# Scan addends of a selective state-space mixer: scaled copies turned back, or matmuls with a diagonal of B

## The diff under test

`wT` (128x512 for each state and sequence) goes. In its place ScalarE writes `b_diag`, the identity matrix scaled by B per partition, 128x128 for each state and sequence. TensorE computes each 128x128 square of an addend as a float32 matmul with the square of `dtuT` as weights and `b_diag` as the moving operand, where it turned a square of `wT` with the identity. ScalarE's first write of a group no longer waits for `dtuT`; TensorE does, once per group. Order, leads and numbers of buffers are the same.

```diff
--- before.py
+++ after.py
@@ -192,7 +192,7 @@
 
         at[0] = front_at
         dtuT = carve(2, GT, DI)
-        wT = carve(WSL, GT, DI)
+        b_diag = carve(WSL, GT, P)
         decay_all = carve(ASL, GW)
         turn_sb = carve(ND, GW)
         h_arena = carve(GW)
@@ -258,7 +258,7 @@
         names = """ids_in weights_in setup_done ids_clean rows_clear columns_clear a_bounded a_exp a_neg var1_ready rstd1_ready
             var2_ready rstd2_ready xn_ready xnT_ready in_ready step_ready conv_started conv_done
             xconv_ready zgate_ready proj_ready c_stored step_read step_logged dt_ready dt2_ready
-            c_kept b_turned bT_ready dtu_turned dtuT_ready wT_ready dbt_ready
+            c_kept b_turned bT_ready dtu_turned dtuT_ready b_diag_ready dbt_ready
             pool_turns dve_turns act_turns dtu_ready decay_ready scan_ready g_ready
             g_used y01_out y23_out yT_ready skip_added yg_ready mix_ready h2_ready var3_ready rstd3_ready
             x2_ready x2_stored h2_stored x2_turned x2T_ready logits_ready logits_read mixer_done shifted
@@ -658,13 +658,10 @@
 
             def with_b(w):
                 q, j = w // GT, w % GT
-                g = q // NS
                 if j == 0 and q >= WSL:
                     act.wait_ge(s["dbt_ready"], ND * (q - WSL + 1))
-                if q % NS == 0:
-                    act.wait_ge(s["dtuT_ready"], g * GT + (GT if g == 0 else j + 1))
-                nc.scalar.activation(wT[:, q % WSL, j, :], dtuT[:, g % 2, j, :], ACT.Copy,
-                                     scale=bT[:, j, q:q + 1]).then_inc(s["wT_ready"], 1)
+                nc.scalar.activation(b_diag[:, q % WSL, j, :], ident[:, :], ACT.Copy,
+                                     scale=bT[:, j, q:q + 1]).then_inc(s["b_diag_ready"], 1)
 
             def decay_of(u):
                 g, n, d = u // STEP_TILES, u // ND % NS, u % ND
@@ -1195,12 +1192,14 @@
 
             def turn_back(u):
                 q, d = u // ND, u % ND
-                pe.wait_ge(s["wT_ready"], GT * q + GT)
+                pe.wait_ge(s["b_diag_ready"], GT * q + GT)
+                if u % STEP_TILES == 0:
+                    pe.wait_ge(s["dtuT_ready"], q // NS * GT + GT)
                 if u >= DSL:
                     pe.wait_ge(s["scan_ready"], u - DSL + 1)
                 for j in range(GT):
-                    ins = nc.tensor.transpose(dbt_ps[u % DSL][:, bass.ts(j, P)], wT[:, q % WSL, j, bass.ts(d, P)],
-                                              ident[:, :])
+                    ins = mm(dbt_ps[u % DSL][:, bass.ts(j, P)], dtuT[:, q // NS % 2, j, bass.ts(d, P)],
+                             b_diag[:, q % WSL, j, :])
                 ins.then_inc(s["dbt_ready"], 1)
 
             def y_add(u):
```

## The computation

```
dt      = softplus(einsum('blr,dr->bld', dt, W_dt) + b_dt)      # [16, 128, 512]
deltaA  = exp(dt[..., None] * A)                                # 16 states per channel
deltaBu = dt[..., None] * Bm[:, :, None, :] * xconv[..., None]  # the addend of the scan
h[t]    = deltaA[t] * h[t-1] + deltaBu[t]                       # along each sequence
y       = einsum('bldn,bln->bld', h, Cm) + xconv * Dskip
```

## Baseline

| | |
|---|---|
| median of three runs | 977.9 us |
| profiled execution: its own time, its span | 975.2 us, 973.2 us |
| scan stage, first to last `turn_back` | 191.3 to 569.5 us |
| window 170 to 600 us: PE, PEld, DVE, ACT, POOL busy | 330.57, 287.29, 372.92, 331.69, 347.73 us |
| mean granted clock in that window | 0.91 of 2.4 GHz |
| PE, turns into addends (L1202) / into y (L1215, three lines) | 165.9 us / 82.0 + 41.7 + 40.9 us |
| PE, work of a group beside its units, all four groups: turns of y, output projection, logits, turns of x2 | 11.1, 35.4, 9.4, 6.0 us |
| PE, turns of dtu of groups 1 to 3 | 7.5 us |

### Its profile

The page is one execution under the profiler, slowest core; times in us unless marked ns, Lnnn a source line. Parts: engine busy times, 40 slices in busy tenths (PEclk is TensorE's granted clock), DMA queues, the critical chain, the costliest instruction groups (busy, mean ns, idle before and its releaser), DMA issues. The chain is left out here.

```text
span 973.2 us, 14008 instructions
## 1 busy us (share of the span) xinstructions
PE 769.4 (79%) x4034; PEld 568.4 (58%) x4035; DVE 616.0 (63%) x994; ACT 506.4 (52%) x836; POOL 517.9 (53%) x422
## 2 busy tenths in 40 slices
PE   0787793288777888789777866379999999999993
PEld 0333341277666786678667745346767766666662
DVE  2847853599889978997999972923333333333331
ACT  0265776399986799679967940022222222222220
POOL 4406435499986899679978960013333333333331
PEclk9998795599999899989999996579999999999997
DMA  5100000111111215121421502646111111111213
GB/s 121 30 16 2 0 2 1 43 44 55 45 44 44 81 40 165 52 70 55 139 84 56 163 1 73 273 143 170 32 32 32 32 32 32 32 32 32 32 28 103
DMA packets 37803, 59.99 MB, mean 62 GB/s; under 512 B 7216, under 2 KB 25136, under 8 KB 37472
## 3 DMA queue, kind: packets, MB, share of 16 engines
q1 hardware_dynamic: 29504, 47.13, 15.0%
q0 software_dynamic: 8256, 12.33, 7.6%
HBM read 49.87 MB, written 11.67 MB: 63 GB/s over the span
## 5 line engine op out<-in xcount | busy, mean ns | idle before, releaser
L666 ACT ACTIVATE arena<-arena 128x512 f32<-128x512 f32 x256 | 181.4, 711 | 56.3 <-PE bank L1202 54.3
L1202 PE MATMUL bank<-ident,arena 128*128 128x128 f32 x1024 | 165.9, 288 | 47.5 <-ACT arena L666 19.2
L672 ACT ACTIVATE arena<-arena 128x508 f32<-128x508 f32 x256 | 180.1, 706 | 11.1 <-DVE arena L875 11.1
L536 POOL DMA_INDIRECT sums<-yt,to_u x39 | 61.9, 1587 | 203.3 <-DVE from_u L1066 99.9
L1202 PEld LDWEIGHTS bank<-ident,arena 128*128 128x128 f32 x1024 | 123.8, 148 | 67.9 <-ACT arena L666 36.0
L890 DVE TENSOR_TENSOR_SCAN hT<-arena,bank 128x512 f32<-128x512 f32 x128 | 152.9, 1208 | 10.4 <-PE bank L1202 5.5
L1118 PE MATMUL bank<-arena,xT 128*128 x312 | 143.5, 604 | 1.1 <-SPq L402 0.7
L1118 PE MATMUL bank<-arena,hT 128*128 x624 | 141.2, 379 | 1.0 <-DVE hT L1079 1.0
L1118 PEld LDWEIGHTS bank<-arena,hT 128*128 128x128 f32 x624 | 115.6, 190 | 15.8 <-issue 1.7
L728 ACT ACTIVATE hact<-bank 128x512 f32<-128x512 f32 x78 | 46.6, 597 | 140.6 <-DVE bank L1073 140.6
L1073 DVE TENSOR_TENSOR bank<-bank,arena 128x512 f32<-128x512 f32 x78 | 54.5, 699 | 84.1 <-PE bank L1118 84.1
(11 more groups left out here) (168 smaller groups left out, 1078.5 us busy)
## 6 DMA issues: line engine op xcount, KB each, us to landing
c_bc<-c_rows SPq DMA_DIRECT2D x64, 256.0 KB, 3.2
arena<-in_w SPq DMA_DIRECT2D x16, 1024.0 KB, 5.9
arena<-in_b SPq DMA_DIRECT2D x1, 4096.0 KB, 17.9
sums<-h_res SPq DMA_DIRECT2D x4, 512.0 KB, 4.4
expert_in<-arena SPq DMA_DIRECT2D x4, 512.0 KB, 5.7
arena<-in_w_in SPq DMA_DIRECT2D x1, 1024.0 KB, 5.2
h_res<-in_b SPq DMA_DIRECT2D x1, 1024.0 KB, 8.6
xt<-expert_in,from_u POOLq DMA_INDIRECT x39, 2.8
```

The source lines that it names most:

```text
L536: nc.gpsimd.indirect_dma_start(out=sum_dram, out_offset=bass.IndirectOffsetOnAxis(ap=to_u[k][:, :], axis=0), in_=yt[:, k, :], in_offset=No ...
L666: nc.scalar.activation(wT[:, q % WSL, j, :], dtuT[:, g % 2, j, :], ACT.Copy, scale=bT[:, j, q:q + 1]).then_inc(s["wT_ready"], 1)
L672: nc.scalar.activation(seqs(decay[u % ASL])[:, :, 1:L], seqs(dt_sb[:, g, d, :])[:, :, 1:L], ACT.Exp, scale=a_sb[:, d, n:n + 1]).then_inc(s ...
L1202: ins = nc.tensor.transpose(dbt_ps[u % DSL][:, bass.ts(j, P)], wT[:, q % WSL, j, bass.ts(d, P)], ident[:, :])
```

## Timing with the edit

The edit cost 2.3% of the run time.

The changed kernel takes 999.09 us (median of four runs, 998.37 to 1001.81) against 979.17 us for the kernel before in the same session: a ratio of 1.0228, 95% interval 1.0181 to 1.0275. It is slower: the medians lie 19.9 us apart, the ratio makes it some 22 us, and the interval leaves 18 to 27 us, since the kernel before scatters by 6 us (974.89 to 981.16). The profiled executions have spans of 996.8 and 973.2 us; that of the kernel before was one of its faster ones (975.2 us), so the 23.6 us between them are a little too much.

The account below looks back on a forecast made before the run. The prediction took TensorE to bound the scan stage: 338 to 363 us of units, about 54 us of side work and 10 us of waits, against 381 us. Taking 35 us of growth, it forecast 1013 us, range 985 to 1032 us.

Parts of the forecast that it names:

- its sum: Scan stage: 338 to 363 us of TensorE units, about 54 us of side work and 10 us of waits, against 381 us.
- ScalarE's relief: Scan stage: ScalarE's 711 ns copy becomes about 0.25 us, but little reaches the end; VectorE and GpSimd stay at 1.22 us.
- a diagonal at 0.25 us: ScalarE in the scan stage: estimated time of one narrow write, a quarter as wide as the 711 ns copy.
- a turn becomes two records of 110 to 122 ns: TensorE's scan unit: eight matmul records cost 0.88 to 0.98 us where four turns cost 0.44 us.
- the middle of 1.37 us a unit: TensorE's predicted time per scan unit, given as 1.32 to 1.42 us, the longest of all engines.
- The forecast's stage: Scan stage: predicted to grow by about 20 to 45 us against 381 us, taken as 35 us.
- work beside the units: TensorE's other work in the scan stage: three quarters of 61.9 us plus 7.5, about 54 us by busy time.
- waits add 10 us: Scan stage: the fixed order leaves some waits for the side chains, put at 10 us.
- The way to the other side: Scan stage: TensorE stays near 1.2 us a unit, ScalarE's slack removes waits; stage about 355 us; 0.1 for over 1% faster.

Follow-up runs that it names:

- the run with 64 columns: The changed kernel with each of its matmuls over 64 moving columns in place of 128, half of each square not computed: 1026.72 us, ratio 1.0534 to the kernel before.

## Review

### Why the forecast was right, and where its sum was off

**The main cause.** The kernel is slower because TensorE became the engine that sets the pace of a scan unit. One float32 turn of a 128x128 square is one record of about 110 ns; the float32 matmul that replaced it is two, each with its own weight load, of 111 ns each. Four squares cost 0.89 us where they cost 0.44, TensorE's unit grew from 0.87 to 1.33 us, and VectorE's scan and GpSimd's product, which start 1.22 us apart at that place, no longer set the pace. The matmul alone, put into the kernel before with ScalarE's wide copies kept, gave 1005.78 us (ratio 1.0306). The diagonals alone, with turns kept on TensorE, gave 968.71 us (ratio 0.9919); together the two ratios make 1.022, the 1.0228 that was measured. With one square in four turned and not multiplied the kernel took 977.59 us (1.0022), since TensorE's unit is then 1.22 us, and with one matmul more per unit it took 1043.6 us (1.0695).

**That ScalarE's relief would bring little, since VectorE and GpSimd stay at 1.22 us: right, by GpSimd alone.** Where units had waited up in the kernel before, VectorE's scans started 1.11 us apart; GpSimd's products never started less than 1.22 us apart, in the kernel before and with the diagonals alone, where their usual distance is 1.23 to 1.24 us. So it is GpSimd that holds the pace when ScalarE is relieved.

```profile
309.77 1.19 DVE L890 TENSOR_TENSOR_SCAN h_own<-arena,bank 128x512 f32<-128x512 f32 x1
...
310.88 1.20 DVE L890 TENSOR_TENSOR_SCAN hT<-arena,bank 128x512 f32<-128x512 f32 x1
```

By itself the relief gained 0.8%, 7 to 8 us, with a stage 6.3 us shorter and a first scan 2.6 us earlier. In the changed kernel the eight diagonals ahead of the loop are written from 187.08 us on, while `dtu` is still being turned; before, the eight scaled copies had to wait for it and began at 188.72 us, and they are wider. A part of the gain can be clock (below). The forecast put a diagonal at 0.25 us. It took 391 ns by its record, and the next activation starts 0.29 us after it, a little above the forecast; ScalarE still had so much slack that it didn't matter. The changed kernel has this gain inside its time.

**That a turn becomes two records of 110 to 122 ns: the mechanism was right, and the sum took too much for it.** The records cost 111 ns, at the low edge. The forecast's 122 ns came from 16 records with 8 moving columns, in the router's logits, and was misread: it divided 1.95 us, the time from the first start to the last end, in which the last record's end overlaps with what follows. The next record of that timeline starts at 546.34 us, 1.81 us after the first of the 16 at 544.53, 113 ns each by their mean (106 ns in the changed kernel, where the same 16 take 1.71 us; only the first differs, the others start 111 to 112 ns apart in both):

```profile
546.34 0.64 PE L1202 MATMUL bank<-ident,arena 128*128 128x128 f32 x4
```

So the middle of 1.37 us a unit was 0.04 us too high, 10 us over 256 units. This is the term that was mis-sized. The forecast's stage comes to 415 us where 405 were measured, so it explains the stage whole; the other 4 us between 1013 and 999.09 us are rounding and the profiled execution of the kernel before, which took 975.2 us where the median was 977.9.

**That work beside the units adds up on top, 54 us, and waits add 10 us: right only as a sum.** The stage took 405 us by the window around it; 256 units of 1.33 us are 340 us, and TensorE was idle for 405 - 383.75 = 21 us. That leaves some 44 us for the work beside the units. The forecast took 54 us, 10 too much, since summed busy times count overlaps, and 10 us for the waits, 11 too little; the two cancel, which is luck. That the work does add to TensorE's pace can be read at an output projection: two scans of the changed kernel start 3.05 us apart around it (319.55 and 322.60 us), 1.33 us for the unit and about 1.7 us for the projection:

```profile
319.29 0.60 PE L1214 MATMUL bank<-ident,arena 128*128 128x128 f32 x4
319.73 2.78 PE L1115 MATMUL bank<-arena 128*128 128x256 f32 x16
322.35 0.60 PE L1214 MATMUL bank<-ident,arena 128*128 128x128 f32 x4
```

The 16 records there are the projection's eight and the next unit's eight.

**The way to the other side, that two records of one matmul would overlap better than the narrow ones, and the time fall to 952 us:** they didn't, since both start 111 ns apart. For 1.2 us a unit one square in four had to be turned instead, and that took 977.59 us, not 952.

**What the sum left out: the clock.** The first units of the stage ran at 1.2 GHz in both kernels, until 196.9 us before and 193.4 us after. Behind them TensorE fell to 1.2 GHz again in eight stretches of the kernel before, 34 us together, and in the changed kernel not once. At 1.2 GHz its unit took 1.71 us (its turns into an addend start at 283.26 and 284.97 us), longer than the 1.22 us of the others. Two windows of the same place, before and then after (columns: PE, PEld, DVE, ACT, POOL busy, clock, DMA share, GB/s):

```profile
340.00:355.00 15.00, 13.81 (x108) 13.21 (x106) 12.04 (x11) 13.59 (x25) 14.08 (x13) 0.89 0.15 54
```

```profile
340.00:355.00 15.00, 15.00 (x137) 15.00 (x137) 11.88 (x12) 8.51 (x19) 14.04 (x12) 1.00 0.27 89
```

The clock goes with the time: over 16 runs of the kernel before in one session, 969.87 us came with a mean clock of 0.918 over the whole program and 979.82 us with 0.901. So the change seems to have bought back a part of its price, by estimate 10 us at most (34 us hold 20 units of 1.71 us, each 0.49 us longer than 1.22 us). No run isolated it.

**What a record pays for.** With 64 moving columns in place of 128, half of each square left out, the records of a unit still started 111 ns apart but for the first (105 ns by their mean), and those over 8 columns, in the router's logits, 111 to 112 ns apart. The first record of such a set shows what the columns alone need: the second starts 58 ns after it with 64 columns and 31 ns after it with 8, while the weight loads all along start 110 to 112 ns apart. A float32 record over 256 columns takes 226 ns in the experts, so the passing of 128 columns is by estimate half of that, 113 ns. At 128 columns the passing of the columns and the loading of the weights then take about the same time, and below that the load is the floor. The Trainium skill (TensorE: Matmul & The Clock Gate, LDWEIGHTS (loading the stationary operand)) puts a load at the number of weight columns over 1.2 GHz, by estimate 107 ns for 128; this trace is close to it, with loads of a float32 matmul starting 111 to 112 ns apart and those of the turns 109 to 110. The price of the change is then the second weight load of each square as much as its second passing of the columns; at 128 columns no run tells them apart.

### What to carry to other kernels

In float32 a transpose of a 128x128 square and a matmul of it aren't the same price on TensorE: 110 against 222 ns here, because the matmul is two records and each loads the weights again. Before giving one engine's work to another, compare the time per unit of all engines in the plain stretch of the loop: here TensorE had 0.35 us of room below the 1.22 us of the others and was given 0.45 us; with 0.11 us less the kernel took what it had taken before (ratio 1.0022), though the 7 to 8 us that ScalarE's relief gives by itself were gone. An engine that is level with another gives back little when it is relieved.

### What the hardware showed that was not expected

- Fewer moving columns cost time. With 64 columns instead of 128 the kernel took 1026.72 us, a ratio of 1.0534 to the kernel before against 1.0228 with all the columns. At the full clock a record kept nearly its pace (105 against 111 ns), but TensorE's granted clock, 1.00 over the whole stage with 128 columns, was 0.90, with stretches at 1.2 GHz while the records show it busy without a pause (20.00 of 20.00 us at a mean of 0.57). Before one such stretch it had run 64-column records nearly back to back, with a wait of 1.23 us once; before the one at 477.54 us its records show it busy for 17.50 of 17.50 us. What exactly lets the clock fall was not isolated.
- With 128 columns the busier TensorE kept its clock. In the stage the granted clock was 0.95 of full before the change, 0.97 with the diagonals and the turns, and 1.00 in the changed kernel.
- At 1.2 GHz the weight loads slow down as well: in the run with 64 columns they start 213 to 214 ns apart there and 111 to 112 ns apart at 2.4 GHz. The unit went from 1.28 to 2.45 us, and eight records from 0.84 to 1.60 us.
